# The last stage of a two-block graph kernel: ScalarE copies two chunks out of PSUM and GpSimd normalises them in SBUF

## The chip, the cores and the metric

The kernel runs on one NeuronCore of one Trainium2 chip. The core has TensorE (PE in the profile; its weight loads are PEld), VectorE (DVE), ScalarE (ACT), GpSimd (POOL) and SyncE (SP), each with its own instruction queue worked through in order, and they meet only at semaphores. SBUF is the working memory, PSUM holds matmul results in eight banks of 128 x 512 float32. The metric is the time of one execution on the device in microseconds, as the median of several runs.

## The reference, cut to what matters

Two graph blocks stand one behind the other, each followed by a residual sum and a layer norm over the last axis. The last stage of the kernel is the last two lines of the second block and the last layer norm:

```python
def _layernorm(x, axis=-1, eps=1e-05):
    m = jnp.mean(x, axis=axis, keepdims=True)
    v = jnp.var(x, axis=axis, keepdims=True)
    return (x - m) / jnp.sqrt(v + eps)

# x: (64, 128, 128) = batches, positions, features
h = jax.nn.relu(_batchnorm(x @ W1.T + b1, g1, be1))
out = h @ W2.T + b2
out = _batchnorm(out, g2, be2)
...
x = _layernorm(x + _L0_gnn_ref(...), axis=-1)     # two graph layers, then four windowed LSTMs
x = _layernorm(x + _L1_gnn_ref(...), axis=-1)     # graph, linear, batch norm, linear, batch norm
```

The second batch norm needs the mean and variance over all 64 x 128 rows, so nothing of the last stage can start until every chunk has been through the second linear layer.

## The kernel before, in words

The 64 batches are handled as CHUNKS = 16 chunks of NB = 4 batches; one chunk is 128 positions (partitions) x 4 rows of 128 features, that is one PSUM bank. I call the 128 x 128 piece of one batch a row, as the code does. The order of all instructions is written out by hand: each engine has one Python function that emits its queue.

Stages before the last: the graph layers, the LSTMs (most of the time), then the first layer norm with the aggregation and the hidden layer, the second linear layer, and the batch norm constants (`scale`, `shift`).

The last stage is `third_pass`, one function of that name for every engine. Chunk c goes through these steps:

- the batch norm is applied in SBUF to the output of the linear layer (`scale_outputs`, L791): chunks 0 and 1 by VectorE and ScalarE, chunks 2 to 15 by GpSimd, two chunks ahead;
- TensorE puts the kept input x1 into bank c mod 8 (L1009) and adds the transposed output to it (L1029). Chunks 14 and 15 are spread over two banks each, so that half of them waits for the end of chunks 8 and 9;
- VectorE takes the statistics of the four rows (L754), then the mean and variance (L760, tile `mean_var`);
- ScalarE takes the square root (L766, `root`), VectorE the reciprocal (L770, `rstd`), GpSimd makes `neg_mean` (L781) and from it `shift_row` = -mean x rstd (L787);
- the rows are normalised straight from PSUM into `normed`: ScalarE takes rows 0 up to `end_by_act(c)` as scale x row + shift (L796), VectorE the others as (row - mean) x rstd (L1288). `end_by_act` is 3 for even chunks, 4 for odd ones, 3 for chunk 13 and 2 for chunks 14 and 15;
- SyncE writes the chunk out (L872). Of the last chunk SyncE writes the second half (L875) and ScalarE the first (L1124).

`normed`, `mean_var`, `root`, `rstd`, `neg_mean` and `shift_row` are rings of RING = 4 buffers: chunk c uses buffer c mod 4, so chunks 11 and 15 share buffer 3. A chunk's rows may be written only when the write to DRAM of the chunk four before it has landed (semaphores `stored`).

The steps are offset: in step j ScalarE normalises chunk j-3 and then takes the root of chunk j-1; VectorE takes the statistics of chunk j-1, the reciprocal of chunk j-2, the mean and variance of chunk j-1 and then its rows of chunk j-2; GpSimd applies the batch norm to chunk j+2 and makes the shift of chunk j-2. The semaphores `part_a` and `part_b` count the chunks that ScalarE and VectorE have ended.

Of the kernel before, what the change touches and what calls it, by code (L numbers as in the profile page):

```python
# [27 lines left out]
NB = 4  # L28
# [3 lines left out]
CHUNKS = B // NB  # L32
# [47 lines left out]
def need(engine, counter, value):  # L80

    if value > 0:
        engine.wait_ge(counter, value)
# [26 lines left out]
def build(nc, x, x_turned, adj, Wg0, Wg1, graph_bias, vectors, Wih, Whh, W1, W2, out):  # L110
    x_v = x
    out_v = out
    with ExitStack() as kept:
        def sem(name):
            return kept.enter_context(nc.semaphore(name))

        bank = [kept.enter_context(nc.psum_tensor(f"bank{n}", [128, COLS], F32)) for n in range(8)]
# [47 lines left out]
        for x_, space in enumerate((work_a, work_b)):  # L165
# [8 lines left out]
        RING = 4  # L174
# [3 lines left out]
        normed = [gnn2.tile(f"normed{k}", [128, NB, D]) for k in range(RING)]  # L178
# [10 lines left out]
        neg_mean, root, rstd, shift_row = (  # L189
            [whole.tile(f"{n}{k}", [128, NB, 1]) for k in range(RING)] for n in ("neg_mean", "root", "rstd", "shift_row"))  # L190
        mean = [mean_var[k][:, :, 0:1] for k in range(RING)]
# [40 lines left out]
        counts_made, first_chunks, b1_added, late_hid_out, last_o_begun, last_o_seen = (  # L232
            sem(n) for n in ("counts_made", "first_chunks", "b1_added", "late_hid_out", "last_o_begun", "last_o_seen"))
        hh_out, o_begun, o_made, o_out, ost_out = (sem(n) for n in ("hh_out", "o_begun", "o_made", "o_out", "ost_out"))
        scaled_by_dve, scaled_by_act, scaled_by_pool, mix_made = (
            sem(n) for n in ("scaled_by_dve", "scaled_by_act", "scaled_by_pool", "mix_made"))

# [293 lines left out]
        EARLY = 4  # L531
# [196 lines left out]
        TAIL = CHUNKS - 2  # L728
        SECOND_BANK = {TAIL: 0, TAIL + 1: 1}
        MAIN = NB // 2  # L730
        mix_bank = bank

        def end_by_act(c):

            return 2 if c >= CHUNKS - 2 else 3 if c == CHUNKS - 3 else 3 + c % 2

        def parts_by_dve(c):

            return sum(end_by_act(n) < NB for n in range(c + 1))

        def wait_ended(engine, c):
            engine.wait_ge(part_a, CHUNKS + c + 1)
            engine.wait_ge(part_b, CHUNKS + parts_by_dve(c))

        def columns(c):
            return slice(c * COLS, (c + 1) * COLS)
# [10 lines left out]
        def ln_aggr(dve, n, k):  # L757
            dve.wait_ge(st_out, n + 1)
            for b in range(NB):
                last = nc.vector.bn_aggr(mean_var[k][:, b, :], st[k][:, b, :])  # L760
            last.then_inc(var_out, 1)
# [10 lines left out]
        def early_rstd(pool, n, k):  # L772
# [2 lines left out]
            pool.wait_ge(early_var_out, n + 1)  # L775
            nc.gpsimd.tensor_tensor(rstd[k][:, :, 0], early_var[k][:, :], minus_half[:, :], ALU.pow).then_inc(early_rstd_out, 1)

        def ln_shift(pool, n, k):

            pool.wait_ge(var_out, n + 1)  # L780
            nc.gpsimd.tensor_scalar(neg_mean[k][:, :, 0], mean_var[k][:, :, 0], -1.0, None, ALU.mult).then_inc(neg_out, 1)  # L781
            pool.wait_ge(neg_out, n + 1)
            if n < EARLY:
                pool.wait_ge(early_rstd_out, n + 1)
            else:
                pool.wait_ge(rstd_out, n + 1 - EARLY)
            nc.gpsimd.tensor_tensor(shift_row[k][:, :, 0], neg_mean[k][:, :, 0], rstd[k][:, :, 0], ALU.mult).then_inc(shift_out, 1)  # L787
# [3 lines left out]
            engine.tensor_scalar(here, here, scale[:, 2, :], shift[:, 2, :], ALU.mult, ALU.add).then_inc(counter, 1)  # L791

        def ln_by_act(act, n, k, rows_of, target_of, batches):
            act.wait_ge(shift_out, n + 1)
            for b in batches:
                last = nc.scalar.activation(target_of(b), rows_of(b), ACT.Identity, bias=shift_row[k][:, b, :],  # L796
                                            scale=rstd[k][:, b, :])
            last.then_inc(part_a, 1)

        def mix_rows(c):  # L800

            def rows(b):
                second = c >= TAIL and b >= MAIN
                return mix_bank[SECOND_BANK[c] if second else c % len(bank)][:, b * D:(b + 1) * D]

            return rows
# [72 lines left out]
        def pool_gnn2(pool):  # L879
# [39 lines left out]
            def third_pass(j):  # L919
                if j + SCALED_AHEAD == CHUNKS - 1:  # L920
                    pool.wait_ge(o_out, CHUNKS)
                if j + SCALED_AHEAD < CHUNKS:
                    scale_outputs(nc.gpsimd, j + SCALED_AHEAD, scaled_by_pool)
                c = at_chunk(j, END_DVE)
                if c is not None:
                    ln_shift(pool, CHUNKS + c, c % RING)

            for c in range(CHUNKS):
                sum_unwritten(c)
# [142 lines left out]
        def act_gnn2(act):  # L1072
# [38 lines left out]
            def third_pass(j):  # L1111
                c = at_chunk(j, END_ACT)
                if c is not None:
                    ring = c % RING
                    if c >= TAIL:
                        need(act, stored[ring], 16 * (c // RING))
                    elif end_by_act(c) < NB:
                        act.wait_ge(part_b, CHUNKS + parts_by_dve(c))
                    else:
                        need(act, stored[ring], 16 * (c // RING))  # L1120
                    ln_by_act(act, CHUNKS + c, ring, mix_rows(c), lambda b: normed[ring][:, b, :], range(end_by_act(c)))
                    if c == CHUNKS - 1:
                        act.wait_ge(part_a, CHUNKS + c + 1)
                        act.dma_start(out_v[:, c * NB:c * NB + MAIN, :], normed[ring][:, 0:MAIN, :]).then_inc(stored[ring], 16)  # L1124
                c = at_chunk(j, START)
                if c is not None:
                    ln_root(act, CHUNKS + c, c % RING)
# [36 lines left out]
            for n in range(2):  # L1164
                at = (CHUNKS - 1) * COLS + n * HALF
                last = nc.scalar.activation(o_all[:, at:at + HALF], last_bank[n][:, 0:HALF], ACT.Identity, bias=cols[:, ROW_B2:ROW_B2 + 1])
# [44 lines left out]
        def dve_gnn2(dve, begun):  # L1211
# [60 lines left out]
            def third_pass(j):  # L1272

                start, end = at_chunk(j, START), at_chunk(j, END_DVE)
                if start is not None:
                    k = start % RING
                    dve.wait_ge(mix_made, start + 1)
                    ln_stats(st[k], mix_rows(start))
                if end is not None:
                    ln_rstd(dve, CHUNKS + end, end % RING)  # L1280
                if start is not None:
                    ln_aggr(dve, CHUNKS + start, start % RING)
                if end is not None and end_by_act(end) < NB:
                    e = end % RING
                    need(dve, stored[e], 16 * (end // RING))
                    dve.wait_ge(rstd_out, CHUNKS + end + 1 - EARLY)
                    for b in range(end_by_act(end), NB):
                        last = nc.vector.tensor_scalar(normed[e][:, b, :], mix_rows(end)(b), mean[e][:, b, 0:1], rstd[e][:, b, 0:1],  # L1288
                                                       ALU.subtract, ALU.mult)
                    last.then_inc(part_b, 1)  # L1290
# [91 lines left out]
```

## Time and profile before

| | us |
|---|---|
| median of 3 runs | 419.73 (418.01 to 419.73) |
| the profiled execution | 418.02 |
| its span, first to last instruction | 415.8 |
| the last stage in it, from the first scaling (388.1) to the end | 27.7 |
| TensorE's granted clock, share of full speed | 0.996 |

All times below are microseconds from the start of the span, unless they are marked ns. A timeline row gives the start, the time from the start of the first to the end of the last instruction merged in it, the engine, the line, the operation, the tiles written and read, their shapes and the count. Starts of neighbouring ScalarE rows are closer together than one row is long, since the engine takes the next instruction in while the last one drains. What occupies the engine is the distance between starts, called pitch here; what another engine waits for is an end.

### The profile page before, as it was taken

How to read it: one execution, taken by the hardware profiler on the slowest of the kernel's cores; microseconds unless marked ns; L12 is line 12 of the kernel's file. 1: busy time of each engine (PE TensorE's matmuls, PEld its weight loads, DVE VectorE, ACT ScalarE, POOL GpSimd, SP SyncE). 2: the span in 40 equal slices, each digit the busy share in tenths (PEclk: the TensorE clock that was granted, in tenths of full speed). 3: DMA queues.
4: the chain of work that ended last, by engine and by line, in shares of the span. 5: the costliest groups of instructions: out<-in, count | busy, mean ns of one | idle time of the engine just before them, and what ended most of it. 6: DMA issues, size and time to landing. Idle time of an engine off the chain costs nothing.

```text
span 415.8 us, 6076 instructions
## 1 busy us (share of the span) xinstructions
PE 403.2 (97%) x2023; PEld 320.4 (77%) x2023; DVE 351.6 (85%) x789; ACT 296.4 (71%) x545; POOL 95.9 (23%) x186
## 2 busy tenths in 40 slices
PE   8999999999999999999999999999999998999991
PEld 8999999987878889999999778878876665344561
DVE  2689998899978779778776999879888999898996
ACT  2566666678668668586676566664789999897597
POOL 2655010000000000000000554441662553000582
PEclk9999999999999999999999999999999999999998
DMA  6433110000100000000000000001102230000045
GB/s 194 150 102 101 53 32 21 2 0 2 50 0 2 0 1 2 0 2 0 1 2 0 0 2 0 2 2 50 52 0 76 78 87 17 0 0 0 27 178 203
DMA packets 9038, 15.48 MB, mean 37 GB/s; under 512 B 1200, under 2 KB 2736, under 8 KB 9008
## 3 DMA queue, kind: packets, MB, share of 16 engines
q1 hardware_dynamic: 7488, 12.41, 9.4%
q0 software_dynamic: 656, 2.10, 1.4%
q10 hardware_dynamic: 864, 0.59, 0.5%
q8 instruction: 16, 0.26, 0.3%
q14 instruction: 14, 0.11, 0.1%
HBM read 10.90 MB, written 4.19 MB: 36 GB/s over the span
## 4 chain that ended last, share of the span: by engine, by line
PE 77%; DVE 11%; ACT 9%; issue 1%; DMA 1%; ACTq 0%; DVEq 0%; POOL 0%; POOLq 0%
PE bank L561 10%; PE bank L563 10%; PE bank L562 10%; PE bank L573 6%; PE bank L575 6%; PE bank L574 6%; PE bank L1005 5%; PE bank L337 3%; ACT normed L796 3%; PE bank L346 3%; PE bank L329 3%; PE bank L361 3%; PE bank L321 3%; DVE st L754 3%; PE bank L322 3%; PE bank L323 3%
## 5 line engine op out<-in xcount | busy, mean ns | idle before, releaser
L615 ACT ACTIVATE gate<-bank,gate_bias 128x512 f32<-128x512 f32 (+1 forms) x182 | 114.6, 668 | 47.9 <-PE bank L575 47.9
L889 POOL TENSOR_TENSOR x<-H_hi,H_lo 128x384 f32<-128x384 f32 (+1 forms) x32 | 29.1, 932 | 201.2 <-DVE H_lo L681 185.4
L561 PE MATMUL bank<-H_hi,w_hi 128*128 128x512 f32 (+1 forms) x182 | 71.0, 390 | 0.7 <-DVE H_lo L681 0.7
L563 PE MATMUL bank<-H_hi,w_lo 128*128 128x512 f32 (+1 forms) x182 | 70.5, 388 | 0.0
L562 PE MATMUL bank<-H_lo,w_hi 128*128 128x512 f32 (+1 forms) x182 | 70.5, 387 | 0.0
L573 PE MATMUL bank<-state_hi,w_hi 128*128 128x512 f32 (+1 forms) x128 | 49.1, 383 | 0.0
L575 PE MATMUL bank<-state_hi,w_lo 128*128 128x512 f32 (+1 forms) x128 | 48.8, 381 | 0.0
L574 PE MATMUL bank<-state_lo,w_hi 128*128 128x512 f32 (+1 forms) x128 | 48.7, 380 | 0.0
L621 ACT ACTIVATE cell_tanh<-cell 128x512 f32<-128x512 f32 (+1 forms) x50 | 30.5, 611 | 20.0 <-DVE cell L659 19.0
L649 DVE TENSOR_TENSOR cell_in<-gate,gate 128x512 f32<-128x512 f32 (+1 forms) x32 | 22.0, 689 | 26.7 <-ACT gate L615 26.6
L393 ACT ACTIVATE p_gate<-bank,gate_bias 128x512 f32<-128x512 f32 x48 | 32.3, 689 | 15.2 <-PE bank L323 15.0
L561 PEld LDWEIGHTS bank<-H_hi,w_hi 128*128 128x128 f32 x182 | 34.2, 188 | 7.6 <-DVE H_lo L681 1.2
L563 PEld LDWEIGHTS bank<-H_hi,w_lo 128*128 128x128 f32 x182 | 34.2, 188 | 6.8
L562 PEld LDWEIGHTS bank<-H_lo,w_hi 128*128 128x128 f32 x182 | 34.2, 188 | 6.4
L666 DVE TENSOR_TENSOR state<-gate,cell_tanh 128x512 f32<-128x512 f32 (+1 forms) x50 | 34.3, 686 | 2.3 <-ACT cell_tanh L621 2.1
L462 DVE TENSOR_TENSOR z<-bank,bias_all 128x512 f32<-128x512 f32 x32 | 21.8, 683 | 10.1 <-PE bank L361 9.7
L573 PEld LDWEIGHTS bank<-state_hi,w_hi 128*128 128x128 f32 x128 | 24.0, 188 | 4.3 <-DVE state_lo L681 0.4
L965 PE MATMUL bank<-hh,w1T 128*128 128x512 f32 x56 | 26.9, 600 | 0.4 <-ACT hh L1070 0.3
L575 PEld LDWEIGHTS bank<-state_hi,w_lo 128*128 128x128 f32 x128 | 24.0, 188 | 4.0
L574 PEld LDWEIGHTS bank<-state_lo,w_hi 128*128 128x128 f32 x128 | 24.0, 188 | 4.0
L681 DVE TENSOR_TENSOR state_lo<-state,state_hi 128x512 fp32r<-128x512 f32 (+1 forms) x32 | 24.1, 754 | 1.1
L656 DVE TENSOR_TENSOR cell<-gate,cell 128x512 f32<-128x512 f32 (+1 forms) x32 | 24.1, 754 | 0.0
(124 smaller groups left out, 828.2 us busy)
## 6 DMA issues: line engine op xcount, KB each, us to landing
xr<-in_x_dram SPq DMA_DIRECT2D x16, 256.0 KB, 2.7
out_dram<-normed SPq DMA_DIRECT2D x15, 256.0 KB, 2.0
xs<-in_x_turned_dram SPq DMA_DIRECT2D x14, 256.0 KB, 2.7
w_nat<-in_Wih_dram POOLq DMA_DIRECT2D x4, 256.0 KB, 3.1
w_nat<-in_Whh_dram POOLq DMA_DIRECT2D x3, 256.0 KB, 3.1
xs<-in_x_turned_dram ACTq DMA_DIRECT2D x2, 128.0 KB, 3.4
xs<-in_x_turned_dram SPq DMA_DIRECT2D x2, 128.0 KB, 3.6
wg<-in_Wg_dram SPq DMA_DIRECT2D x2, 64.0 KB, 3.2
```

Source lines behind the costliest of these rows:

```text
L393: nc.scalar.activation(p1_gate[lstm % SLOTS][g][:, :], gate_bank[g][:, :], FUNCS[g], bias=gate_bias[:, g:g + 1]).then_inc(p1_gates_out, 1)
L561: nc.tensor.matmul(ps, w_hi[p - 1][0][:, g, :], in_hi, start=True, stop=False)
L562: nc.tensor.matmul(ps, w_hi[p - 1][0][:, g, :], in_lo, start=False, stop=False)
L563: last = nc.tensor.matmul(ps, w_lo[p - 1][0][:, g, :], in_hi, start=False, stop=step == 0)
L573: nc.tensor.matmul(ps, w_hi[p - 1][1][:, g, :], state_hi[x][:, 0:n], start=False, stop=False)
L574: nc.tensor.matmul(ps, w_hi[p - 1][1][:, g, :], state_lo[x][:, 0:n], start=False, stop=False)
L575: nc.tensor.matmul(ps, w_lo[p - 1][1][:, g, :], state_hi[x][:, 0:n], start=False, stop=True).then_inc(gates_made[x], 1)
L615: nc.scalar.activation(gate[x][g][:, 0:n], gate_bank_of(x, g)[:, 0:n], FUNCS[g], bias=gate_bias[:, j:j + 1]).then_inc(gates_out[x], 1)
L621: nc.scalar.activation(cell_tanh[x][:, 0:n], cell[x][:, 0:n], ACT.Tanh).then_inc(tanh_out[x], 1)
L666: nc.vector.tensor_tensor(state[x][:, 0:n], gate[x][O][:, 0:n], cell_tanh[x][:, 0:n], ALU.mult).then_inc(state_made[x], 1)
L889: return nc.gpsimd.tensor_tensor(summed, hi, lo, ALU.add)
L965: nc.tensor.matmul(hid_bank[k][h][:, :], w1T[:, h, :], agg2[c], start=True, stop=True).then_inc(hid_made, 1)
```

## The change

ScalarE now takes all four rows of chunks 10 and 13 itself. For chunks 11 and 12 (`COPIED`) it does not normalise: it copies the whole 128 x 512 bank into `normed` in one instruction and counts that as its part. GpSimd no longer makes a shift for these two chunks; after the copy it normalises the four rows in place in SBUF, one `tensor_scalar` of 128 x 128 each, and counts the chunk in the new semaphore `rows_by_pool`. VectorE has no rows left in chunks 10 to 13. Whoever waits for the end of a chunk now waits for `rows_by_pool` too, and VectorE waits for it before it overwrites `mean_var` of chunk 11 with that of chunk 15. Since two shifts fall away, the waits on `neg_out` and `shift_out` count them out (`shifts_made`).

```diff
+        COPIED = (CHUNKS - 5, CHUNKS - 4)
...
-            return 2 if c >= CHUNKS - 2 else 3 if c == CHUNKS - 3 else 3 + c % 2
+            return 2 if c >= CHUNKS - 2 else NB if c >= CHUNKS - 6 else 3 + c % 2
...
+        def chunks_by_pool(c):
+            return sum(n in COPIED for n in range(c + 1))
...
         def wait_ended(engine, c):
             engine.wait_ge(part_a, CHUNKS + c + 1)
             engine.wait_ge(part_b, CHUNKS + parts_by_dve(c))
+            need(engine, rows_by_pool, chunks_by_pool(c))
...
                 c = at_chunk(j, END_DVE)
-                if c is not None:
+                if c is not None and c not in COPIED:
                     ln_shift(pool, CHUNKS + c, c % RING)
+                if c is not None and c - 1 in COPIED:
+                    normalise_copied(c - 1)
+
+            def normalise_copied(c):
+                k = c % RING
+                pool.wait_ge(rstd_out, CHUNKS + c + 1 - EARLY)
+                pool.wait_ge(part_a, CHUNKS + c + 1)
+                for b in range(NB):
+                    rows = normed[k][:, b, :]
+                    last = nc.gpsimd.tensor_scalar(rows, rows, mean[k][:, b, :], rstd[k][:, b, :], ALU.subtract, ALU.mult)
+                last.then_inc(rows_by_pool, 1)
...
-                    ln_by_act(act, CHUNKS + c, ring, mix_rows(c), lambda b: normed[ring][:, b, :], range(end_by_act(c)))
+                    if c in COPIED:
+                        act.wait_ge(mix_made, c + 1)
+                        nc.scalar.copy(normed[ring][:, :, :].rearrange("p b d -> p (b d)"), mix_bank[c % len(bank)][:, :]).then_inc(part_a, 1)
+                    else:
+                        ln_by_act(act, CHUNKS + c, ring, mix_rows(c), lambda b: normed[ring][:, b, :], range(end_by_act(c)))
...
+                    need(dve, rows_by_pool, chunks_by_pool(start - RING))
                     ln_aggr(dve, CHUNKS + start, start % RING)
```

How the queues stand, row by row. A row is one instruction (or several alike, with their count): its line, operation, tile written and tiles read, and the semaphores it waits for. The digit behind a tile's name is its buffer; the number after the underscore only tells tiles apart. Line numbers of the changed kernel are those of its own file: there L773 is the root, L807 a ScalarE row, L792 and L798 the two halves of a shift, L802 the scaling, L947 a GpSimd row.

ScalarE, chunks 10 to 13, before:

```order
L796 ACTIVATE normed2_137<-bank2,shift_row2_167,rstd2_163 128x128 x2
L766 ACTIVATE root0_157<-mean_var0_149,eps_169 128x4 [waits var_out]
L796 ACTIVATE normed3_138<-bank3,shift_row3_168,rstd3_164 128x128 [waits shift_out,stored3]
L796 ACTIVATE normed3_138<-bank3,shift_row3_168,rstd3_164 128x128 x3
L766 ACTIVATE root1_158<-mean_var1_150,eps_169 128x4 [waits var_out]
L796 ACTIVATE normed0_135<-bank4,shift_row0_165,rstd0_161 128x128 [waits shift_out,part_b]
L796 ACTIVATE normed0_135<-bank4,shift_row0_165,rstd0_161 128x128 x2
L766 ACTIVATE root2_159<-mean_var2_151,eps_169 128x4 [waits var_out]
L796 ACTIVATE normed1_136<-bank5,shift_row1_166,rstd1_162 128x128 [waits shift_out,part_b]
L796 ACTIVATE normed1_136<-bank5,shift_row1_166,rstd1_162 128x128 x2
L766 ACTIVATE root3_160<-mean_var3_152,eps_169 128x4 [waits var_out]
```

and with the change:

```order
L807 ACTIVATE normed2_137<-bank2,shift_row2_167,rstd2_163 128x128 x3
L773 ACTIVATE root0_157<-mean_var0_149,eps_169 128x4 [waits var_out]
L1145 COPY normed3_138<-bank3 128x512 [waits mix_made,stored3]
L773 ACTIVATE root1_158<-mean_var1_150,eps_169 128x4 [waits var_out]
L1145 COPY normed0_135<-bank4 128x512 [waits mix_made,stored0]
L773 ACTIVATE root2_159<-mean_var2_151,eps_169 128x4 [waits var_out]
L807 ACTIVATE normed1_136<-bank5,shift_row1_166,rstd1_162 128x128 [waits shift_out,stored1]
L807 ACTIVATE normed1_136<-bank5,shift_row1_166,rstd1_162 128x128 x3
L773 ACTIVATE root3_160<-mean_var3_152,eps_169 128x4 [waits var_out]
```

Thirteen rows of 128 x 128 have become eight rows and two copies; the three roots between them stand where they stood, and no copy waits for a shift.

GpSimd, from its last scaling (of chunk 15) to its end, before; buffers 3, 0, 1, 2, 3 are chunks 11 to 15:

```order
L791 TENSOR_SCALAR hid0_139<-hid0_139,scale_182,shift_184 128x512 [waits o_out]
L781 TENSOR_SCALAR neg_mean3_156<-mean_var3_152 128x4 [waits var_out]
L787 TENSOR_TENSOR shift_row3_168<-neg_mean3_156,rstd3_164 128x4 [waits rstd_out,neg_out]
L781 TENSOR_SCALAR neg_mean0_153<-mean_var0_149 128x4 [waits var_out]
L787 TENSOR_TENSOR shift_row0_165<-neg_mean0_153,rstd0_161 128x4 [waits rstd_out,neg_out]
L781 TENSOR_SCALAR neg_mean1_154<-mean_var1_150 128x4 [waits var_out]
L787 TENSOR_TENSOR shift_row1_166<-neg_mean1_154,rstd1_162 128x4 [waits rstd_out,neg_out]
L781 TENSOR_SCALAR neg_mean2_155<-mean_var2_151 128x4 [waits var_out]
L787 TENSOR_TENSOR shift_row2_167<-neg_mean2_155,rstd2_163 128x4 [waits rstd_out,neg_out]
L781 TENSOR_SCALAR neg_mean3_156<-mean_var3_152 128x4 [waits var_out]
L787 TENSOR_TENSOR shift_row3_168<-neg_mean3_156,rstd3_164 128x4 [waits rstd_out,neg_out]
```

and with the change:

```order
L802 TENSOR_SCALAR hid0_139<-hid0_139,scale_182,shift_184 128x512 [waits o_out]
L947 TENSOR_SCALAR normed3_138<-normed3_138,mean_var3_152,rstd3_164 128x128 [waits part_a,rstd_out]
L947 TENSOR_SCALAR normed3_138<-normed3_138,mean_var3_152,rstd3_164 128x128 x3
L792 TENSOR_SCALAR neg_mean1_154<-mean_var1_150 128x4 [waits var_out]
L798 TENSOR_TENSOR shift_row1_166<-neg_mean1_154,rstd1_162 128x4 [waits rstd_out,neg_out]
L947 TENSOR_SCALAR normed0_135<-normed0_135,mean_var0_149,rstd0_161 128x128 [waits part_a,rstd_out]
L947 TENSOR_SCALAR normed0_135<-normed0_135,mean_var0_149,rstd0_161 128x128 x3
L792 TENSOR_SCALAR neg_mean2_155<-mean_var2_151 128x4 [waits var_out]
L798 TENSOR_TENSOR shift_row2_167<-neg_mean2_155,rstd2_163 128x4 [waits rstd_out,neg_out]
L792 TENSOR_SCALAR neg_mean3_156<-mean_var3_152 128x4 [waits var_out]
L798 TENSOR_TENSOR shift_row3_168<-neg_mean3_156,rstd3_164 128x4 [waits rstd_out,neg_out]
```

The shifts of chunks 11 and 12 are gone; the rows of chunk 11 now stand ahead of the shift of chunk 13, and the rows of chunk 12 between the shift of 13 and the shifts of 14 and 15.

VectorE, from its row of chunk 13 to the mean and variance of chunk 15 (`mean_var3`), before:

```order
L1288 TENSOR_SCALAR normed1_136<-bank5,mean_var1_150,rstd1_162 128x128 [waits rstd_out,stored1]
L754 BN_STATS st3_148<-bank7 128x6 [waits mix_made]
L754 BN_STATS st3_148<-bank7 128x6
L754 BN_STATS st3_148<-bank1 128x6 x2
L770 RECIPROCAL rstd2_163<-root2_159 128x4 [waits root_out]
L760 BN_AGGR mean_var3_152<-st3_148 128x2 [waits st_out]
L760 BN_AGGR mean_var3_152<-st3_148 128x2 x3
```

and with the change:

```order
L761 BN_STATS st3_148<-bank7 128x6 [waits mix_made]
L761 BN_STATS st3_148<-bank7 128x6
L761 BN_STATS st3_148<-bank1 128x6 x2
L777 RECIPROCAL rstd2_163<-root2_159 128x4 [waits root_out]
L767 BN_AGGR mean_var3_152<-st3_148 128x2 [waits st_out,rows_by_pool]
L767 BN_AGGR mean_var3_152<-st3_148 128x2 x3
```

The row of chunk 13 is gone from in front, and the mean and variance of chunk 15 wait for `rows_by_pool`, that is for the rows of chunk 11.

## Rows read from the trace of the kernel before

**Rows 1.** The page: its first line, and busy time, share and count by engine.

```profile
span 415.8 us, 6076 instructions
...
PE 403.2 (97%) x2023; PEld 320.4 (77%) x2023; DVE 351.6 (85%) x789; ACT 296.4 (71%) x545; POOL 95.9 (23%) x186
```

**Rows 2.** Chain that ended last, 406.4 to 413.3: its sum by line, then pieces (start, us, what).

```profile
by line: ACT normed L796 71.5%; ACT root L766 19.3%; issue 9.5%
...
412.46 0.80 ACT normed L796 x2
```

**Rows 3.** Timeline of ScalarE: rows of chunks 10, 11, 13 to 15, roots of 12 and 15.

```profile
406.26 1.30 ACT L796 ACTIVATE normed<-bank,shift_row,rstd 128x128 f32<-128x128 f32 x3
407.29 0.46 ACT L766 ACTIVATE root<-mean_var,eps 128x4 f32<-128x4 f32 x1
407.48 1.67 ACT L796 ACTIVATE normed<-bank,shift_row,rstd 128x128 f32<-128x128 f32 x4
...
410.25 1.36 ACT L796 ACTIVATE normed<-bank,shift_row,rstd 128x128 f32<-128x128 f32 x3
411.35 0.45 ACT L766 ACTIVATE root<-mean_var,eps 128x4 f32<-128x4 f32 x1
411.55 1.71 ACT L796 ACTIVATE normed<-bank,shift_row,rstd 128x128 f32<-128x128 f32 x4
```

**Rows 4.** Timeline of VectorE: chunk 12's reciprocal to chunk 15's.

```profile
407.79 0.18 DVE L770 RECIPROCAL rstd<-root 128x4 f32<-128x4 f32 x1
...
409.72 0.38 DVE L1288 TENSOR_SCALAR normed<-bank,mean_var,rstd 128x128 f32<-128x128 f32 x1
410.02 0.88 DVE L754 BATCH_NORM_STATS2 st<-bank 128x6 f32<-128x128 f32 x4
410.82 0.16 DVE L770 RECIPROCAL rstd<-root 128x4 f32<-128x4 f32 x1
410.94 0.38 DVE L760 BATCH_NORM_AGGREGATE mean_var<-st 128x2 f32<-128x6 f32 x4
...
411.85 0.17 DVE L770 RECIPROCAL rstd<-root 128x4 f32<-128x4 f32 x1
```

**Rows 5.** Timeline of GpSimd: a shift's two halves, a scaling, the last shift.

```profile
404.99 0.22 POOL L781 TENSOR_SCALAR neg_mean<-mean_var 128x4 f32<-128x4 f32 x1
405.30 0.20 POOL L787 TENSOR_TENSOR shift_row<-neg_mean,rstd 128x4 f32<-128x4 f32 x1
405.48 0.77 POOL L791 TENSOR_SCALAR hid<-hid,scale,shift 128x512 f32<-128x512 f32 x1
406.21 0.22 POOL L781 TENSOR_SCALAR neg_mean<-mean_var 128x4 f32<-128x4 f32 x1
...
412.16 0.20 POOL L787 TENSOR_TENSOR shift_row<-neg_mean,rstd 128x4 f32<-128x4 f32 x1 [0.54 <-DVE rstd L770]
```

**Rows 6.** Timeline of ScalarE in the first pass: a 128 x 512 copy and its neighbour.

```profile
315.52 0.58 ACT L1070 COPY hh<-bank 128x512 f32<-128x512 f32 x1
315.99 1.28 ACT L1075 ACTIVATE hid<-bank,cols 128x512 f32<-128x512 f32 x2
```

**Rows 7.** Groups by form, GpSimd, 391 to 406: count, busy us, mean ns, idle before.

```profile
L791 POOL TENSOR_SCALAR hid<-hid,scale,shift 128x512 f32<-128x512 f32 x11 | 8.5, 768 | 0.0
```

**Rows 8.** Timeline of GpSimd among the LSTMs: 128 x 128 tensor_tensor.

```profile
307.92 0.40 POOL L917 TENSOR_TENSOR x<-x,rstd 128x128 f32<-128x128 f32 x1
308.27 0.85 POOL L914 TENSOR_TENSOR x<-res,mean_var 128x128 f32<-128x128 f32 x1
309.20 0.73 POOL L917 TENSOR_TENSOR x<-x,rstd 128x128 f32<-128x128 f32 x1
```

**Rows 9.** Timeline of VectorE in the same stretch.

```profile
308.04 0.82 DVE L666 TENSOR_TENSOR state<-gate,cell_tanh 128x512 f32<-128x512 f32 x1 [1.05 <-ACT cell_tanh L621]
```

**Rows 10.** Writes to DRAM (tile out_dram): durations ns min/median/max, then us to landing.

```profile
L1124 ACTq DMA_DIRECT2D out_dram<-normed x1: 359/359/359, 413.3 to 413.3; - x1
...
DMA to landing us min/median/max: 2.0/2.0/2.3
```

More of the change, by code:

```diff
@@ L234, in build @@
         hh_out, o_begun, o_made, o_out, ost_out = (sem(n) for n in ("hh_out", "o_begun", "o_made", "o_out", "ost_out"))
+        rows_by_pool = sem("rows_by_pool")
         scaled_by_dve, scaled_by_act, scaled_by_pool, mix_made = (
@@ L776, in early_rstd, with shifts_made @@
             nc.gpsimd.tensor_tensor(rstd[k][:, :, 0], early_var[k][:, :], minus_half[:, :], ALU.pow).then_inc(early_rstd_out, 1)
+        def shifts_made(n):
+            return n + 1 - (chunks_by_pool(n - CHUNKS) if n >= CHUNKS else 0)
         def ln_shift(pool, n, k):
@@ L781, in ln_shift @@
             nc.gpsimd.tensor_scalar(neg_mean[k][:, :, 0], mean_var[k][:, :, 0], -1.0, None, ALU.mult).then_inc(neg_out, 1)
-            pool.wait_ge(neg_out, n + 1)
+            pool.wait_ge(neg_out, shifts_made(n))
             if n < EARLY:
@@ L793, in ln_by_act @@
         def ln_by_act(act, n, k, rows_of, target_of, batches):
-            act.wait_ge(shift_out, n + 1)
+            act.wait_ge(shift_out, shifts_made(n))
             for b in batches:
@@ L1114, in third_pass @@
                     ring = c % RING
-                    if c >= TAIL:
+                    if c >= TAIL or c in COPIED:
                         need(act, stored[ring], 16 * (c // RING))
```

## Prediction

> **What bounds the kernel now.** I read the page first, for the shares of the whole span: TensorE is busy for 97% of it and sets the pace of nearly everything before the last stage [rows 1]. The change touches only the last 10 us, where TensorE is through with chunks 10 to 13 and nobody waits for it, so the shares of the span say nothing here and the stretch has to be read by itself. The chain of waits over 406.4 to 413.3 is nothing but ScalarE: 71.5% its rows, 19.3% its roots, the rest small gaps [rows 2]. The timeline of ScalarE shows why: between 406.26 and 411.35 it never stops; three rows take 407.29 - 406.26 = 1.03, that is 0.343 a row, and a root keeps it for 407.48 - 407.29 = 0.19 [rows 3]. VectorE is a close second: its reciprocal of chunk 12 starts at 407.79, 0.04 after the root of ScalarE ended (407.29 + 0.46 = 407.75), so it waits for ScalarE, but by little [rows 3, 4]. At the very end the two are tied: chunk 15's mean and variance end at 410.94 + 0.38 = 411.32, and its root starts at 411.35 [rows 3, 4]. GpSimd has nothing but shifts after its last scaling at 405.48 [rows 5].
>
> From the root of chunk 15 the end is a relay: root ends 411.80, VectorE's reciprocal 411.85 to 412.02, GpSimd's shift 412.16 to 412.36, ScalarE's two rows of chunk 15 from 412.46 to 413.26, then the write, issued at about 413.3, which lands 2.0 later [rows 2 to 5, 10]. What the change does to the time is what it does to this 413.26.
>
> **What ScalarE and VectorE save.** ScalarE loses 13 rows in chunks 10 to 13 (3 + 4 + 3 + 3) and gets 8 rows and two copies. Five rows fewer are 5 x 0.343 = 1.72. A 128 x 512 copy from PSUM stands in the first pass: the next instruction starts 315.99 - 315.52 = 0.47 after it [rows 6]; two are 0.94. Saved: 0.78. VectorE loses one row in each of chunks 10, 12 and 13; one costs 410.02 - 409.72 = 0.30, so 0.90 is saved [rows 4]. If these were all, the tie at chunk 15 would be reached 0.8 to 0.9 earlier.
>
> **What GpSimd gets.** Two shifts go, and eight `tensor_scalar` of 128 x 128 come. No such shape is in the trace, but the same operation with two operands by partition is, on 128 x 512: 0.77, next start after 406.21 - 405.48 = 0.73; and on 128 x 4 (one immediate) 0.22 [rows 5]. On a straight line that is (0.77 - 0.22)/508 = 1.08 ns an element, so 0.22 + 124 x 0.00108 = 0.35 for a row, and 0.32 from start to start, since consecutive ones overlap by 0.04. Lower bound: a quarter of the large one, 0.77/4 = 0.19, if nothing were fixed. Upper bound: the dearer two-tensor operation of this shape, 0.40 long, 0.35 from start to start where nothing holds it (307.92 to 308.27) [rows 8]; with a stall between instructions I allow 0.48. I take 0.32, since it is the same operation; four rows are 1.28.
>
> Those rows stand in the queue ahead of shifts that ScalarE needs, and that is the new path. Worked through from the last row that is unchanged:
>
> - ScalarE: four rows of chunk 10, root of 12 at 407.29 + 0.34 = 407.63, copy of chunk 11 at 407.82. Its length is 0.58 [rows 6], but ScalarE's ends lag its starts when it is full (a root ends 0.46 after its start here), so I take the end as 0.75 after the start, 408.57.
> - GpSimd starts chunk 11's rows 0.14 later (as its shift follows the reciprocal, 412.02 to 412.16 [rows 4, 5]), 408.71, and is free at 409.99. Then the shift of 13: its second half starts 405.30 - 404.99 = 0.31 after its first [rows 5], 410.30, and ends 410.50.
> - ScalarE has copied chunk 12 and taken the root of 14 by about 410.0, and now waits. It starts the rows of 13 at 410.60 (0.10 after the shift, as 412.36 to 412.46). In the kernel before they start at 410.25 [rows 3]. Four rows instead of three: the root of chunk 15 starts at 410.60 + 1.37 = 411.97, not 411.35. It ends about 0.35 later (0.45 in the full queue of before, less after a wait; my estimate), at 412.32; reciprocal 412.36 to 412.53.
> - GpSimd meanwhile does chunk 12's rows, from 410.30 + 0.18 = 410.48 to 411.76; shift of 14 from 412.07 to 412.27; the second half of shift 15 from 412.67 (0.14 after the reciprocal) to 412.87.
> - ScalarE: rows of 14 from 412.37, free at 413.06; rows of 15 from 413.06, end about 413.83.
>
> Against 413.26 that is **+0.57**. VectorE's two other new duties are covered: its mean and variance of chunk 15 now wait for chunk 11's rows (410.03), but its own queue reaches them only at about 410.6 (reciprocal of 12 at 408.13, 0.34 later with its root, then 0.27 + 0.80 + 0.11 + 0.30 + 0.80 + 0.11 [rows 4]); and that is 0.3 before it did, a saving that ScalarE's root does not take up. The cover is 0.6 wide: GpSimd rows over 0.47 would use it up. Nobody stands behind TensorE's waits, since those concern chunks 0 to 9. SyncE's write of chunk 11 moves from about 408.9 to 410.1 and lands by 412.2, just ahead of VectorE's rows of chunk 15 in the same buffer (about 412.6), so it costs nothing; the writes of 12, 13, 14 and 15 then go out within 2 us, and the longest landing seen is 2.3 against 2.0 [rows 10]: 0 to 0.3, of which I take 0.
>
> The bounds through the same relay: at 0.19 a row, ScalarE's rows of 13 start at 410.08, and the end is 413.25: 0.0. At 0.35 it is +0.8, at 0.48 +1.85 (each 0.01 a row is 0.08, as all eight lie on the path).
>
> **One rule against the trace.** GpSimd's 128 x 512 operation shows 1.08 ns an element above its fixed part [rows 5]. The Trainium skill, GPSIMD Engine Reference, section 3.1, says that a body of at most two operations is bound by its port at 1.03 cycles an element, which at the engine's 1.2 GHz would be 0.86 ns. By that a row would cost 0.03 less and the sum would be +0.3 in place of +0.57; the trace's slope is the one I use.
>
> **The rivals.** (a) *The saved work comes through*: if GpSimd were never late, the relay of chunk 15 would start 0.8 earlier: 417.2 against the profiled run, 418.9 against the median. For it: GpSimd has nothing but shifts after 406.2, so there is room for 2.6 of rows. Against it: the relay above needs less than 0.19 a row only to break even, and the shifts of 13, 14 and 15 stand behind the rows in the queue. (b) *GpSimd is blocked by VectorE*: among the LSTMs the same 128 x 128 operation took 0.85, with 0.93 to the next start, while VectorE ran a 128 x 512 operation on two tensors [rows 8, 9]. At 0.93 a row the end would be 8 x 0.61 = 4.9 later still, together +5.5, 423.5: slower. Against it: in the last stage VectorE's statistics and rows read PSUM, and eleven scalings beside them averaged 768 ns, none slowed [rows 7]. It decides from 0.51 a row on (2.1 us in all). The Trainium skill, SBUF — State Buffer, section "Who interferes with whom", says that VectorE and GpSimd share a port pair as an exclusive lock, which a VectorE instruction with at most one SBUF input outside the two-port modes does not take; by that rule, the eleven unslowed scalings agree.
>
> **How the numbers follow.** The profiled execution took 418.02, so its sum is 418.6. The median of the runs shown is 419.73, 1.7 above it, with another run at 418.01: the kernel shows two levels. Since two of the three runs lie on the upper one, I name the median's own level: 419.73 + 0.57 = 420.3. The range takes in both levels and the bounds: 418.02 + 0.0 = 418.0 at the lower end, 419.73 + 1.8 = 421.5 at the upper. Chances: the forecast with its bounds 0.88, (a) 0.07, (b) 0.05. Half a per cent is 2.1 us, about what a measurement of this kernel can tell from no change. The forecast and (a) both lie inside it; but if before and after fall on different levels, 1.7 + 0.57 = 2.3 would show as slower, which I give 0.03. So faster 0.02, same 0.90, slower 0.08.
>
> **What would show it.** In the changed profile: the copies at 0.55 to 0.75 each; GpSimd rows of 0.30 to 0.40; ScalarE idle for about 0.6 before the rows of chunk 13, released by GpSimd's shift; the root of chunk 15 starting near 412.0; and GpSimd in the chain that ended last, where it now has no share. The prediction is wrong if ScalarE does not wait before chunk 13 (GpSimd rows under 0.2), if VectorE's mean and variance of chunk 15 wait for GpSimd (rows over 0.47), or if the stretch before 406 differs at all.

## The result and the profile after

The changed kernel takes 422.50 us (median of 5 runs, 422.19 to 422.74), the kernel before 418.46 in the same comparison (median of 5, 417.81 to 419.73). The ratio is 1.0095, 95% interval [1.0077, 1.0113]: about 4.0 us slower, where 420.3, at most 421.5, and "no change" had been forecast. Here and below medians and ratios are over runs in the fast state; slow ones, with a much longer span whatever the kernel, are left out (one of the kernel before, at 507, and two of copy_10, at 681 and 1047).

The page of the changed kernel, its first line and the busy times, against [rows 1]:

```profile
span 420.5 us, 6072 instructions
...
PE 402.9 (96%) x2023; PEld 320.1 (76%) x2023; DVE 350.6 (83%) x786; ACT 296.0 (70%) x542; POOL 101.6 (24%) x190
```

The span grows by 4.7. GpSimd is busy for 101.6 instead of 95.9: 5.7 more, although two shifts of 0.42 are gone, so the eight rows are busy for about 6.5. The other engines do slightly less than before. Where it lands is seen in the chain of waits over 406.4 to the end (sum by line, then pieces: start, us, what), against [rows 2]:

```profile
by line: POOL normed L947 37.6%; ACT normed L807 20.8%; issue 11.1%; ACT normed L1145 3.3%; POOL neg_mean L792 2.9%; POOL shift_row L798 2.8%; ACT root L773 2.5%; POOLq L944 0.2%; POOLq L797 0.1%; ACTq L805 0.1%
...
408.39 0.48 ACT normed L1145
...
409.04 0.73 POOL normed L947
...
409.84 2.35 POOL normed L947 x3
...
413.44 2.35 POOL normed L947 x3
...
416.09 0.21 POOL shift_row L798
```

GpSimd, which had no share in this chain, now has two blocks of rows in it, each of four, and with them the shifts behind. From 408.87, the end of the first copy, up to the shift of chunk 14 it is GpSimd alone: neither ScalarE's rows of chunk 13 nor the root of chunk 15 is in it. The timeline of GpSimd (start, us, engine, line, operation, tiles, count, idle time before), against [rows 5]:

```profile
405.76 0.77 POOL L802 TENSOR_SCALAR hid<-hid,scale,shift 128x512 f32<-128x512 f32 x1
409.04 3.15 POOL L947 TENSOR_SCALAR normed<-normed,mean_var,rstd 128x128 f32<-128x128 f32 x4 [2.51 <-ACT normed L1145]
412.17 0.23 POOL L792 TENSOR_SCALAR neg_mean<-mean_var 128x4 f32<-128x4 f32 x1
412.48 0.20 POOL L798 TENSOR_TENSOR shift_row<-neg_mean,rstd 128x4 f32<-128x4 f32 x1
412.66 3.14 POOL L947 TENSOR_SCALAR normed<-normed,mean_var,rstd 128x128 f32<-128x128 f32 x4
...
416.09 0.20 POOL L798 TENSOR_TENSOR shift_row<-neg_mean,rstd 128x4 f32<-128x4 f32 x1
```

Four rows of 128 x 128 take 3.15, that is 0.78 from start to start: one quarter of the data takes as long as the scaling of 128 x 512 in the first row here (0.77). In the queue the shift of chunk 13 ends at 412.68 and that of chunk 14 at 416.29. The timeline of ScalarE, against [rows 3]:

```profile
407.90 0.49 ACT L773 ACTIVATE root<-mean_var,eps 128x4 f32<-128x4 f32 x1
408.09 0.78 ACT L1145 COPY normed<-bank 128x512 f32<-128x512 f32 x1
408.90 0.30 ACT L773 ACTIVATE root<-mean_var,eps 128x4 f32<-128x4 f32 x1
409.11 0.56 ACT L1145 COPY normed<-bank 128x512 f32<-128x512 f32 x1
410.09 0.30 ACT L773 ACTIVATE root<-mean_var,eps 128x4 f32<-128x4 f32 x1 [0.42 <-DVE mean_var L767]
412.77 1.51 ACT L807 ACTIVATE normed<-bank,shift_row,rstd 128x128 f32<-128x128 f32 x4 [2.39 <-POOL shift_row L798]
414.16 0.30 ACT L773 ACTIVATE root<-mean_var,eps 128x4 f32<-128x4 f32 x1
416.38 1.50 ACT L807 ACTIVATE normed<-bank,shift_row,rstd 128x128 f32<-128x128 f32 x4 [1.92 <-POOL shift_row L798]
```

From 410.4 on ScalarE mostly stands idle: it waits 2.39 for the shift of 13 and 1.92 for the shift of 14. Of VectorE, against [rows 4], the mean and variance of chunk 15 and its reciprocal:

```profile
412.22 0.38 DVE L767 BATCH_NORM_AGGREGATE mean_var<-st 128x2 f32<-128x6 f32 x4 [1.31 <-POOL normed L947]
...
414.50 0.18 DVE L777 RECIPROCAL rstd<-root 128x4 f32<-128x4 f32 x1 [1.28 <-ACT root L773]
```

VectorE waits 1.31 for the rows of chunk 11. The last ScalarE row ends at 417.88, against 413.26 before; this execution is 0.26 late already at the root of chunk 11 (406.34 instead of 406.08), ahead of anything that the change touches. In the variants of the changed kernel below that start lies between 406.01 (shift_first) and 406.34 (one_row), so it varies from one execution to the next, and 4.36 of the difference belong to the change.

### The profile page after: what moved, and what is told of

The parts are those of the page before. It is cut to its first block, busy times and chain, and to the rows that moved or that the text cites. A ratio compares the mean times of both kernels' runs of the same rounds, so it can differ in the third digit from the quotient of the medians.

```text
span 420.5 us, 6072 instructions
## 1 busy us (share of the span) xinstructions
PE 402.9 (96%) x2023; PEld 320.1 (76%) x2023; DVE 350.6 (83%) x786; ACT 296.0 (70%) x542; POOL 101.6 (24%) x190
## 4 chain that ended last, share of the span: by engine, by line
PE 76%; DVE 11%; ACT 8%; POOL 2%; issue 1%; DMA 1%; ACTq 0%; DVEq 0%; POOLq 0%
PE bank L562 10%; PE bank L564 10%; PE bank L563 10%; PE bank L574 6%; PE bank L576 6%; PE bank L575 6%; PE bank L1027 5%; PE bank L338 3%; PE bank L347 3%; PE bank L330 3%; PE bank L362 3%; PE bank L322 3%; ACT normed L807 3%; DVE st L761 3%; PE bank L323 3%; PE bank L324 3%
```

## The experiments

Ratios are to the kernel before, measured on the same chip, with their 95% intervals. Its median was 418.16 to 418.18 in these comparisons. What is said of single instructions comes from one profiled execution of each version.

### What a GpSimd instruction costs (p_forms, p_forms2)

```diff
             for j in range(CHUNKS + END_DVE):
                 third_pass(j)
+            pool.wait_ge(mix_made, CHUNKS)
+            pool.wait_ge(shift_out, 2 * CHUNKS)
...
+            for _ in range(4):
+                nc.gpsimd.tensor_scalar(at(128), at(128), scale[:, 2, :], shift[:, 2, :], ALU.subtract, ALU.mult)
...
```

> The kernel before, with 36 GpSimd tensor_scalar instructions appended behind its last shift, four of each of nine forms, when no other engine has work left: multiply and add with two operands by partition on 512, 256 and 128 columns; subtract and multiply with two operands by partition on 512 and 128 columns; the same on 128 columns with the mean and reciprocal tiles of a chunk, and multiply and add with those; two immediates on 128; one immediate and one operation on 128. They change none of the outputs; the time is not of interest, only the length of each form. My theory after the changed kernel (a row of 128 columns took 0.79 us): the subtract-multiply pair is the slow thing, so subtract-multiply on 128 shows about 0.78 and multiply-add on 128 about 0.35. Rival 1, a large fixed cost of two operands by partition: all two-operand forms on 128 show about 0.65 to 0.78, and 512 columns of the same operation little more; the immediate forms 0.35. Rival 2, a lock held by VectorE: with VectorE idle every 128-column form shows about 0.35.

The timeline of GpSimd, one row for each form, four instructions in each. In order: multiply-add on 512, 256 and 128; subtract-multiply on 512 and 128; subtract-multiply and multiply-add on 128 with a chunk's own operands; subtract-multiply with two immediates; multiply alone with an immediate.

```profile
412.94 3.03 POOL L956 TENSOR_SCALAR hid<-hid,scale,shift 128x512 f32<-128x512 f32 x4 [0.18 <-POOL shift_row L787]
415.94 2.19 POOL L959 TENSOR_SCALAR hid<-hid,scale,shift 128x256 f32<-128x256 f32 x4
418.09 1.76 POOL L962 TENSOR_SCALAR hid<-hid,scale,shift 128x128 f32<-128x128 f32 x4
419.81 8.29 POOL L965 TENSOR_SCALAR hid<-hid,scale,shift 128x512 f32<-128x512 f32 x4
428.06 3.15 POOL L968 TENSOR_SCALAR hid<-hid,scale,shift 128x128 f32<-128x128 f32 x4
431.17 3.16 POOL L971 TENSOR_SCALAR hid<-hid,mean_var,rstd 128x128 f32<-128x128 f32 x4
434.28 1.78 POOL L974 TENSOR_SCALAR hid<-hid,mean_var,rstd 128x128 f32<-128x128 f32 x4
435.99 2.52 POOL L977 TENSOR_SCALAR hid<-hid 128x128 f32<-128x128 f32 x4
438.42 2.06 POOL L980 TENSOR_SCALAR hid<-hid 128x128 f32<-128x128 f32 x4
```

From the distances of the starts, divided by four: multiply-add 0.75, 0.54 and 0.43; subtract-multiply 2.06 and 0.78. Which tiles the operands come from makes no difference (0.78 and 0.43 again). The fixed part is nearly the same for both pairs: on a straight line through 128 and 512 columns it is 0.32 and 0.35, but an element costs (0.75 - 0.43)/384 = 0.83 ns in one and (2.06 - 0.78)/384 = 3.33 ns in the other. Immediates in place of operands by partition bring subtract-multiply to 0.61, still far above 0.43. So it is the pair of operations, and what it adds is mostly a cost per element. The theory holds in kind, though multiply-add takes 0.43 and not the expected 0.35. The large fixed cost (rival 1) falls, and so does the lock held by VectorE (rival 2): with VectorE idle the row costs what it cost in the changed kernel.

> The kernel before with 30 GpSimd instructions appended behind its last shift, three of each of ten forms, no other engine working; outputs unchanged. All operands by partition: add-multiply, multiply-subtract, multiply-multiply, subtract alone and multiply alone on 128 columns; subtract alone and multiply alone on 512; a tensor_tensor multiply with a broadcast operand on 128; a tensor_tensor subtract with a broadcast mean on 4 x 128; and multiply-add on 128 again. In the first series multiply-add on 128 took 0.44 from start to start and subtract-multiply 0.78. Theory 'one fast pair': only multiply-add (one fused step) is fast, every other pair takes 0.78, single operations about 0.4 on 128. Rival 'subtract is slow': the forms with subtract take 0.78, also alone, and add-multiply and multiply-multiply 0.44.

The same view, three instructions in each row. In order, on 128: add-multiply, multiply-subtract, multiply-multiply, subtract alone, multiply alone; on 512: subtract alone, multiply alone; tensor_tensor multiply on 128 and subtract on 512, with a broadcast operand; multiply-add on 128.

```profile
414.41 1.32 POOL L956 TENSOR_SCALAR hid<-hid,neg_mean,rstd 128x128 f32<-128x128 f32 x3 [0.18 <-POOL shift_row L787]
415.70 2.38 POOL L959 TENSOR_SCALAR hid<-hid,scale,shift 128x128 f32<-128x128 f32 x3
418.07 1.32 POOL L962 TENSOR_SCALAR hid<-hid,scale,shift 128x128 f32<-128x128 f32 x3
419.36 1.77 POOL L965 TENSOR_SCALAR hid<-hid,scale 128x128 f32<-128x128 f32 x3
421.10 1.78 POOL L968 TENSOR_SCALAR hid<-hid,scale 128x128 f32<-128x128 f32 x3
422.85 4.66 POOL L971 TENSOR_SCALAR hid<-hid,scale 128x512 f32<-128x512 f32 x3
427.47 4.66 POOL L974 TENSOR_SCALAR hid<-hid,scale 128x512 f32<-128x512 f32 x3
432.08 1.13 POOL L977 TENSOR_TENSOR hid<-hid,rstd 128x128 f32<-128x128 f32 x3
433.15 3.06 POOL L980 TENSOR_TENSOR hid<-hid,mean_var 128x512 f32<-128x512 f32 x3
436.18 1.33 POOL L983 TENSOR_SCALAR hid<-hid,scale,shift 128x128 f32<-128x128 f32 x3
```

Neither theory holds as it was put. Add-multiply and multiply-multiply are as fast as multiply-add (0.43), so there is more than one fast pair; multiply-subtract takes 0.79, so a subtract in either place makes the slow kind; but a single operation is slow too, with multiply as with subtract (0.58 on 128, 1.54 on 512). A multiply alone on 512 columns costs twice what the pair multiply-add costs on them. Fast here are the pairs that were tried of add and multiply only; why, these runs do not show. In a `tensor_tensor` the subtract is not the slow thing: in the trace of the kernel before the sixteen subtracts of L914 and the sixteen multiplies of L917, both 128 x 128, have medians of 399 and 398 ns.

### The rows by multiply and add (mul_add)

```diff
-                if c is not None and c not in COPIED:
+                if c is not None:
                     ln_shift(pool, CHUNKS + c, c % RING)
...
-                    last = nc.gpsimd.tensor_scalar(rows, rows, mean[k][:, b, :], rstd[k][:, b, :], ALU.subtract, ALU.mult)
+                    last = nc.gpsimd.tensor_scalar(rows, rows, rstd[k][:, b, :], shift_row[k][:, b, :], ALU.mult, ALU.add)
```

(the rows wait for `shift_out` in place of `rstd_out`, and `shifts_made` counts all shifts again)

> The changed kernel, but GpSimd makes the shifts of chunks 11 and 12 too and normalises their rows as row x rstd + shift, multiply and add, the form that took 0.44 from start to start instead of 0.78. The relay with 1.76 for a chunk's rows: rows of 11 from 409.04, shift of 13 at 411.31, ScalarE's rows of 13 at 411.41, root of 15 at 412.8, rows of 12 until 413.05, ScalarE's last rows end at 415.2. That is 2.7 before the changed kernel and 1.9 behind the kernel before: about 420.3, ratio 1.0045. If the length of GpSimd's rows were not what costs the time, it stays at 422.5, 1.009.

Measured: 419.65, ratio 1.0028 [1.0013, 1.0043]. GpSimd's rows in its timeline:

```profile
408.93 1.75 POOL L947 TENSOR_SCALAR normed<-normed,rstd,shift_row 128x128 f32<-128x128 f32 x4
...
411.14 1.75 POOL L947 TENSOR_SCALAR normed<-normed,rstd,shift_row 128x128 f32<-128x128 f32 x4
```

Another pair of operations takes 2.85 us off (422.50 to 419.65; the two ratios, each from its own comparison, say 2.8), with the same rows on the same engine in the same places, and two shifts more. Eight rows at 0.35 less are 2.8. What is left, 1.5 against 418.16 (0.5 to 1.8 by the interval), is the relay with rows of 0.43. The 2.7 that was expected against the changed kernel came out; the expected 1.0045 did not, it lies above the interval. It was taken from the last rows at 415.2 against 413.26, and 0.26 of that is the late start of the one execution of the changed kernel from which the relay was drawn.

### Fewer rows, no rows (one_row, no_rows)

```diff
-                for b in range(NB):
+                for b in range(1):
```

> The changed kernel, but GpSimd normalises one of the four rows of chunks 11 and 12; three rows of each are left as ScalarE copied them, so that part of the normalisation is left out. Theory that the eight GpSimd rows lie one behind the other on the path to the end, each 0.78 from start to start: six fewer take 6 x 0.78 = 4.7 from the relay until another wait takes over; the relay with 0.78 in place of 1.28 for a chunk ends earlier than the kernel before by up to 0.2, so the time is that of the kernel before, 418.3 to 418.7, ratio about 1.000. If instead the copies or the new waits cost the time, the ratio stays near 1.009.

Measured: 418.31, ratio 1.0007 [0.9989, 1.0024], as expected. So the copies and the new waits cost nothing that can be measured; the rows do.

```diff
-                for b in range(NB):
-                    rows = normed[k][:, b, :]
-                    last = nc.gpsimd.tensor_scalar(rows, rows, mean[k][:, b, :], rstd[k][:, b, :], ALU.subtract, ALU.mult)
+                last = nc.gpsimd.tensor_scalar(early_var[k][:, :], mean_var[k][:, :, 1], EPS, None, ALU.add)
```

> The changed kernel without any normalisation of chunks 11 and 12: in place of each chunk's four GpSimd rows stands one operation on 128 x 4, so both chunks are written out as copied. This is what the change could bring if GpSimd's rows cost nothing. By the relay the copies leave ScalarE waiting for VectorE before the root of chunk 14, its rows of 13 start at about 410.1, the root of 15 behind them at 411.5, and the last rows end at 413.0 to 413.2: at most 0.2 before the kernel before, ratio 0.999 to 1.000. If the rival of the prediction holds, that all saved work comes through, it is 0.8 earlier, ratio 0.998.

Measured: 418.10, ratio 0.9998 [0.9982, 1.0013]. That is the limit of the idea: with GpSimd's work for nothing, no gain that can be measured. The lower end of the interval, 0.9982, lies next to the 0.998 of rival (a), so the time alone hardly shuts it out; the timeline of ScalarE does:

```profile
410.04 0.30 ACT L773 ACTIVATE root<-mean_var,eps 128x4 f32<-128x4 f32 x1 [0.42 <-DVE mean_var L767]
410.24 1.48 ACT L807 ACTIVATE normed<-bank,shift_row,rstd 128x128 f32<-128x128 f32 x4
411.61 0.30 ACT L773 ACTIVATE root<-mean_var,eps 128x4 f32<-128x4 f32 x1
```

Its root of chunk 14 waits 0.42 for VectorE, whose mean and variance are ready no earlier; then it does its own four rows of chunk 13, and the last root starts at 411.61, 5.31 after the root of chunk 11 (406.30), against 5.27 in the kernel before (411.35 and 406.08). The work saved on ScalarE is spent waiting, and the fourth row of chunk 13 lies right before the last root; with three rows the root would by these rows start up to 0.3 earlier, which was not tried.

### Whose wait is on the path (own_mean, shift_first)

```diff
-        mean_var = [whole.tile(f"mean_var{k}", [128, NB, 2]) for k in range(RING)]
+        mean_var = [whole.tile(f"mean_var{k}", [128, NB, 2]) for k in range(RING + 1)]
...
-                    need(dve, rows_by_pool, chunks_by_pool(start - RING))
```

(and the fifth buffer in place of buffer 3 wherever chunk 15's mean or variance is written or read)

> The changed kernel, with a fifth buffer for the mean and variance of chunk 15, so that VectorE no longer waits for GpSimd's rows of chunk 11 before them. Theory that the path is ScalarE's rows of 13 behind GpSimd's shift, then the root of 15 behind these rows: VectorE's wait of 1.31 goes, and the time does not move, 422.5 and 1.009 to 1.010. Rival, the new wait of VectorE is on the path: up to 1.3 is won, 421.2, ratio 1.0065.

Measured: 422.65, ratio 1.0105 [1.0072, 1.0137]: no gain. VectorE's reciprocal of chunk 15, in its timeline:

```profile
414.18 0.18 DVE L777 RECIPROCAL rstd<-root 128x4 f32<-128x4 f32 x1 [2.63 <-ACT root L773]
```

The wait of 1.31 has gone, and the wait behind it, for ScalarE's root, is 2.63 instead of 1.28. It was covered. The theory has the outcome right, but its path is not the one that sets the end. This reciprocal is over at 414.36, and GpSimd gets to the shift of chunk 14, which ScalarE's next rows wait for, only behind the rows of chunk 12:

```profile
415.77 0.20 POOL L798 TENSOR_TENSOR shift_row<-neg_mean,rstd 128x4 f32<-128x4 f32 x1
416.06 1.50 ACT L807 ACTIVATE normed<-bank,shift_row,rstd 128x128 f32<-128x128 f32 x4 [1.92 <-POOL shift_row L798]
```

So the root of chunk 15 has more than 1 us to spare, and nothing that brings it forward can move the end.

```diff
                 if c is not None and c not in COPIED:
                     ln_shift(pool, CHUNKS + c, c % RING)
-                if c is not None and c - 1 in COPIED:
-                    normalise_copied(c - 1)
+                if c == COPIED[-1] + 1:
+                    for copied in COPIED:
+                        normalise_copied(copied)
```

> The changed kernel, but GpSimd makes the shift of chunk 13 ahead of the rows of chunk 11, and the rows of 11 and 12 follow one behind the other. Theory that the length of all eight rows counts, wherever the shift of 13 stands, since the shifts of 14 and 15 still stand behind them: ScalarE's wait before the rows of 13 goes (2.4), the one before the rows of 14 grows by more, the last rows end 0.5 later than in the changed kernel, about 423.0, ratio 1.011. Rival, the order of the queue is at fault and only the wait before chunk 13 costs: 2.4 earlier, 420.1, ratio 1.004.

Measured: 422.93, ratio 1.0114 [1.0081, 1.0147]. ScalarE, in its timeline:

```profile
409.95 1.49 ACT L807 ACTIVATE normed<-bank,shift_row,rstd 128x128 f32<-128x128 f32 x4
413.28 0.30 ACT L773 ACTIVATE root<-mean_var,eps 128x4 f32<-128x4 f32 x1 [1.85 <-DVE mean_var L767]
416.51 1.50 ACT L807 ACTIVATE normed<-bank,shift_row,rstd 128x128 f32<-128x128 f32 x4 [2.94 <-POOL shift_row L798]
```

The rows of 13 now start without a wait, at 409.95; the waits that follow are 1.85 (the root of 15, behind VectorE, which waits for the rows of 11) and 2.94 (the shift of 14). Moving one shift ahead moves the wait on. The eight rows, one behind the other, occupy 6.24 of GpSimd's time between the shift of 13 and the shifts of 14 and 15. Only the shift of 13 was moved: the changed kernel has the reciprocal of chunk 14 at 410.75, so its shift could also stand ahead of the rows of chunk 12, which no run tried. The rows of 12 would then end later than now and their write with them, so what that order would give is open.

### One chunk where GpSimd has room (copy_10)

```diff
-        COPIED = (CHUNKS - 5, CHUNKS - 4)
+        COPIED = (CHUNKS - 6,)
...
+                if c is not None and c - 1 in COPIED:
+                    normalise_copied(c - 1, range(0, MAIN))
+                if c is not None and c - 2 in COPIED:
+                    normalise_copied(c - 2, range(MAIN, NB))
```

(with the multiply-add rows of mul_add, and `end_by_act` as in the kernel before for chunks 11 to 13)

> One chunk instead of two, at another place and with the cheaper operation: ScalarE copies chunk 10, GpSimd normalises it as row x rstd + shift (0.44 a row), two rows behind the shift of 11 and two behind the shift of 12, where it otherwise waits; chunks 11 to 13 are as in the kernel before. By the relay no shift that ScalarE waits for comes late, and the last rows end up to 0.1 before those of the kernel before, since VectorE keeps its rows of 12 and 13: ratio 0.9995 to 1.000, 418.0 to 418.2. If GpSimd cannot take any chunk without loss, it is above 1.001.

Measured: 418.23, ratio 1.0005 [0.9988, 1.0022]. GpSimd's rows in its timeline:

```profile
407.26 0.88 POOL L949 TENSOR_SCALAR normed<-normed,rstd,shift_row 128x128 f32<-128x128 f32 x2
...
408.59 0.88 POOL L949 TENSOR_SCALAR normed<-normed,rstd,shift_row 128x128 f32<-128x128 f32 x2
```

They take 0.43 each, and ScalarE does not wait for the shifts right behind them. But chunk 10 is complete only at 409.47, so its write starts at 409.55 and takes 2.05 in the chain of waits; VectorE's rows of chunk 14 go into the same buffer and wait for it, and the reciprocal of chunk 15 stands behind them:

```profile
411.63 0.73 DVE L1318 TENSOR_SCALAR normed<-bank,mean_var,rstd 128x128 f32<-128x128 f32 x2 [0.17 <-DMA out_dram<-normed]
412.27 0.17 DVE L777 RECIPROCAL rstd<-root 128x4 f32<-128x4 f32 x1
412.88 0.81 ACT L807 ACTIVATE normed<-bank,shift_row,rstd 128x128 f32<-128x128 f32 x2 [0.40 <-POOL shift_row L798]
```

So one shift is late after all, the last one, by way of the write: the last rows end at 413.69, 0.36 behind the kernel before once the 0.07 later start of the root of chunk 11 is taken off, where up to 0.1 ahead was expected. The time of the kernel does not show this: it is that of the kernel before, to what can be measured. No version tried beats the kernel before.

## Why the prediction was wrong, point by point

- **The new path: right.** GpSimd's rows of chunks 11 and 12 with the shifts behind them, then ScalarE's rows of 14 and 15. The chain after shows it, and the signs named for it came true in kind: GpSimd in the chain, and ScalarE idle before the rows of 13, released by GpSimd's shift, though for 2.39 and not 0.6.
- **The copies: their length right, their pitch not seen.** They were 0.78 and 0.56 long; the first ended 0.78 after its start, where 0.75 was taken. The 0.47 from start to start, and with it the 0.78 saved on ScalarE, shows nowhere: the roots behind the copies start 0.81 and 0.98 after them, the first when VectorE's mean and variance have just ended (408.87), the second after a wait of 0.42 for them.
- **GpSimd's row: wrong, and this alone made the miss.** The prediction said 0.32, "since it is the same operation", with 0.48 as the upper bound. It is 0.78. The instruction is the same, but the operations within it are not: [rows 5] showed multiply-add, and the rows are subtract-multiply, at four times the cost per element. With 0.78 the relay of the prediction gives 0.57 + 8 x 0.46 = 4.25 after the last unchanged root; 4.36 was seen: the other terms of the relay together were within 0.11. mul_add is the direct test: the other pair of operations alone gives back 2.85.
- **A second, smaller fault in the same term.** The line was drawn through a 512-column form with two operands by partition and a 4-column form with one immediate and one operation. Its fixed part came out too small and its slope too steep (0.22 and 1.08 ns an element against 0.32 and 0.83), so multiply-add on 128 columns costs 0.43 and not 0.32; with it the working would have given +1.45, and mul_add measured 1.5, and 1.53 at the last rows of its profiled execution (414.96 against 413.26, less 0.17 for its later start).
- **The rule weighed against the trace.** The Trainium skill, GPSIMD Engine Reference, section 3.1, has a body of at most two operations at 1.03 cycles an element; at 1.2 GHz that is 0.86 ns, an estimate from the page's figure. For multiply-add the runs agree (0.83 ns). For subtract-multiply they show 3.33 ns, and for multiply alone (1.54 - 0.58)/384 = 2.5 ns; there the measurement decides against it.
- **VectorE's new wait: the threshold right, the row beyond it.** The prediction let the wait appear above 0.47 a row and named it as a sign of being wrong. At 0.78 it did appear, at 1.31. But own_mean shows that it did not move the end: the shift of chunk 14 comes later than the reciprocal of 15, so the end does not hang on the root of 15.
- **Rival (b), the slower one: nearer in its price, wrong in its cause.** It had 0.93 a row and 423.5, against the measured 0.78 and 422.50, and it set the point of decision at 0.51 a row, which the row is past. But no lock held by VectorE is behind it: with VectorE idle the same instruction takes 0.78 as well (p_forms). So the range was cut at a bound that was too low (0.48, from another operation), and the one case beyond it came close by luck, for a reason that does not hold.
- **Rival (a): refuted** by no_rows, in which GpSimd's part costs next to nothing and the last root still comes no earlier.
- **The base.** The point forecast started from 419.73, the median of three runs; over 12 to 23 runs the kernel before has 418.16 to 418.18. The miss in the change itself is therefore larger than 422.5 - 420.3 suggests: 4.0 to 4.3 against 0.57. It was luck that the high base brought the forecast nearer.
- **The stretch before 406.** It was to be a sign of being wrong if it differed at all. It differed: the root of chunk 11 came 0.26 late, as the rows before it did. But it comes at different times in variants that have the same code up to there, so the sign was too strict and says nothing of the change.

## What to carry to other kernels

Before work is moved to GpSimd, find a row with the very pair of operations, the operand kinds and the width that it will run, and where there is none, widen the bound by what the other operations on that engine show: here subtract-multiply in place of multiply-add was worth 2.85 us. The same formula can often be written in the fast pair, as x * rstd + shift, which mul_add did, or as (x + neg_mean) * rstd, which was timed only by itself. And work put into a queue ahead of a short instruction that others wait for is paid for as soon as it is longer than the wait that stood there anyway, even on an engine that is idle for most of the stretch: one row of 0.78 for each chunk cost nothing that could be measured, four rows cost 4.4 of their 6.2. Ask also when the finished data leaves: in copy_10 the rows fitted in, and the later write held up the buffer's next user.

## What the runs showed of the hardware that was not expected

In one execution of each series, on GpSimd a `tensor_scalar` with float32 in SBUF and its operands by partition, from start to start: multiply-add, add-multiply and multiply-multiply 0.43 on 128 columns (multiply-add 0.75 on 512); subtract-multiply 0.78 and 2.06, multiply-subtract 0.79; one operation alone, subtract or multiply, 0.58 and 1.54. A single multiply is thus dearer than a multiply with an add behind it. A `tensor_tensor` with a broadcast operand took 0.36 on 128 columns (multiply, 432.08 to 433.15 for three) and 1.01 on 512 (subtract): less than a single-operation `tensor_scalar` with the same operation (0.58 and 1.54).
